# First-half Q and gate of a recurrent layer with a quantised feed-forward: prefix product in four column strips of one PSUM bank, four banks for the steps, statistics in two pieces, loads in another order

**Profiler page.** The page is one execution under the profiler, slowest core; times in us unless marked ns, Lnnn a source line. Parts: engine busy times, 40 slices in busy tenths (PEclk is TensorE's granted clock), DMA queues, the critical chain, the costliest instruction groups (busy, mean ns, idle before and its releaser), DMA issues.

```text
span 5855.1 us, 80388 instructions; the slowest of 8 cores (5823.6 to 5855.1 us)
## 1 busy us (share of the span) xinstructions
PE 5288.9 (90%) x26296; PEld 2452.9 (42%) x26296; DVE 2934.7 (50%) x4333; ACT 2254.5 (39%) x3324; POOL 1133.8 (19%) x1508
## 2 busy tenths in 40 slices
PE   5888896578999955899999999998999999999998
PEld 3333342234444422344444444443454444544444
DVE  4334353753444637647667677676533333332331
ACT  4444344234111443346666566555421221212210
POOL 0111045420111554101111111111111111211111
PEclk9998898789999977999999999999999999999999
DMA  6787666664999766546666666688588887888876
GB/s 166 111 127 132 114 161 192 166 183 143 222 241 239 191 191 178 159 155 202 203 192 202 199 201 203 183 236 213 168 235 238 223 234 232 238 238 227 231 216 187
DMA packets 423015, 1137.82 MB, mean 194 GB/s; under 512 B 41680, under 2 KB 189136, under 8 KB 398032
## 3 DMA queue, kind: packets, MB, share of 16 engines
q1 hardware_dynamic: 171216, 704.78, 39.9%
q0 software_dynamic: 214528, 394.34, 31.3%
q10 hardware_dynamic: 36864, 33.57, 1.8%
HBM read 1057.02 MB, written 192.94 MB: 213 GB/s over the span
## 4 chain that ended last, share of the span: by engine, by line
PE 66%; DMA 13%; DVE 8%; issue 6%; ACT 6%; POOL 1%; ACTq 0%; DVEq 0%; SPq 0%; POOLq 0%
PE ps L1751 26%; PE ps L1685 21%; PE ps L1501 11%; DMA ab<-w 5%; PE ps L1558 3%; DMA wq<-qo 2%; DMA wq<-fo 2%; DVE t L894 2%; PE ps L1646 2%; ACT junk L1221 2%; DMA xs<-xr 1%; PE ps L1492 1%; DVE y L898 1%; ACT ab L1255 1%; DVE bst L725 1%
## 5 line engine op out<-in xcount | busy, mean ns | idle before, releaser
L1685 PE MATMUL ps<-wf,xset 128*128 128x512 fp8e4 x7168 | 1573.4, 382 | 38.9 <-DVE ps L992 25.9
L1751 PE MATMUL ps<-wf,sl 128*128 128x512 fp8e4 x7168 | 1583.8, 379 | 0.0
L1501 PE MATMUL ps<-xn,wr 128*128 128x512 bf16 x6144 | 1404.1, 391 | 133.2 <-ACT gst L1236 47.1
L1685 PEld LDWEIGHTS ps<-wf,xset 128*128 128x128 f16 x7168 | 702.4, 98 | 892.4 <-issue 70.7
L1751 PEld LDWEIGHTS ps<-wf,sl 128*128 128x128 f16 x7168 | 691.9, 98 | 792.9
L1501 PEld LDWEIGHTS ps<-xn,wr 128*128 128x128 bf16 x6144 | 610.5, 100 | 916.4 <-issue 249.7
L1359 ACT ACTIVATE g<-ps,E 128x512 f32<-128x512 f32 x512 | 347.3, 678 | 531.5 <-PE ps L1685 401.3
L584 POOL DMA_DIRECT2D hTM<-ht x256 | 142.7, 557 | 1551.6 <-ACT ht L1367 1492.3
L1447 ACT ACTIVATE sg<-ps,E 128x512 f32<-128x512 f32 x128 | 86.2, 687 | 922.2 <-PE ps L1751 877.8
L1255 ACT ACTIVATE ab<-ab 128x1024 f32<-128x1024 f32 x256 | 269.8, 1054 | 406.6 <-DMA ab<-w 398.1
L1386 ACT ACTIVATE sl<-ps 128x1024 f16<-128x1024 bf16 x256 | 260.2, 1023 | 368.5 <-PE ps L1646 368.5
(11 more groups left out here) (168 smaller groups left out, 4672.1 us busy)
## 6 DMA issues: line engine op xcount, KB each, us to landing
wf<-wq SPq DMA_DIRECT2D x672, 512.0 KB, 5.3
ab<-w SPq DMA_DIRECT2D x256, 512.0 KB, 5.0
fw<-w SPq DMA_DIRECT2D x72, 1024.0 KB, 11.4
xs<-xr SPq DMA_DIRECT2D x64, 1024.0 KB, 7.4
hTM<-ht POOLq DMA_DIRECT2D x256, 256.0 KB, 4.5
hs<-hTM POOLq DMA_DIRECT2D x128, 512.0 KB, 8.8
bw<-w SPq DMA_DIRECT2D x56, 1024.0 KB, 7.1
pf<-xpref POOLq DMA_DIRECT2D x96, 512.0 KB, 13.1
```

Source lines behind the costliest of these rows:

```text
L1501: mm = b.matmul(ps[bank][:, :], wr[r % 6][:, 128 * dc:128 * dc + 128], xn_at(dc, n), start=(dc == 0), stop=(dc == 15))
L1685: mm = b.matmul(bk(g, PROD_BANK[pi])[:, :], set_at(k, pi)[:, 256 * kc + 128 * g:256 * kc + 128 * g + 128], wf[r % 8][:, 512 * kc:512 * kc ...
L1751: mm = b.matmul(bk(g, PROD_BANK[pi])[:, :], a[:, 256 * kc + 128 * g:256 * kc + 128 * g + 128], wf[2 + r % 6][:, 512 * kk:512 * kk + 512], ...
```

**Old kernel.**

| what | value |
|---|---|
| time, 3 runs | median 6070.1 us (5858.11 to 6472.68) |
| the profiled execution | 5856.89 us; span of its slowest core 5855.1 us |
| granted TensorE clock, mean of a core | 0.954 to 0.957 |
| TensorE, VectorE, ScalarE busy over the span | 90%, 50%, 39% |
| TensorE busy in 30 to 60, 60 to 90, 90 to 120 us | 7.63, 21.39, 28.01 us of 30 each |
| TensorE busy in 120 to 700 us | 492.1 us of 580 (sum of seven stretches) |
| granted clock in 120:180, 400:500, 600:700 us | 0.94, 0.90, 0.85 |
| the same in 700:800, 800:900 us | 0.98, 1.00 |
| TensorE's waits in 120 to 720 us | gate evictions 47.1 us, Q evictions 31.9 us, BASE 4.9 us |
| prefix matmuls | 384, 86.8 us busy, mean 379 ns |
| VectorE, two tiles of x, from one statistics start to the next pair's | 10.1 us (64.40 to 74.50) |
| VectorE, from ScalarE's last sums to BASE complete | 5.3 us (259.30 to 264.61) |
| projection matmuls of the first 830 us | 2397, 575.6 us busy, mean 403 ns |

**Reference program.**

```python
def recurrent(x, Wq, Wv, Wg, Wo, beta, ln_g, ln_b):       # x normalised over its 2048 columns first
    q, v = x @ Wq, x @ Wv                                  # 16 heads of 128
    lam = sigmoid(beta)                                    # one decay per head
    states[t] = lam * states[t - 1] + v[t]                 # along the sequence of 16384 tokens
    y = layernorm(q * states) * ln_g + ln_b
    return (y * silu(x @ Wg)) @ Wo
# s = recurrent(xn, ...);  g = silu(ffn(xn, w1, w2)), ternary weights;  result: x + s * g
```

**Patch.**

- The four prefix products of a tile write four strips of 32 partitions of bank 4, each from its own strip of 32 columns of TensorE (BASE is padded with zeros to 32 columns). Before, they wrote 16 partitions in each of four banks.
- The freed banks let the steps of Q and gate of the first half rotate over four banks (0, 1, 5, 6), and a step waits for the eviction of the step four before it, not two.
- ScalarE takes the statistics of the first of its two tiles behind step 20 + 4g and of the second behind step 21 + 4g, with the eviction between them.
- The identity is loaded first, the other constants after four tiles of x; the second to sixth weight load wait for the first normalised tile of x, the first prefix loads for the tenth. The powers of lambda are taken later.
- The mean over the prefix sum is taken with one reduction and one small matmul with a constant matrix (`same`, ones where row and column agree modulo 32); the transposes are 4 of 128 columns and not 16 of 16.

```diff
+QBANK = (0, 1, 5, 6)
...
-        zb = at("zb", 2048, BF16, OST + 8192)
+        zb = at("zb", 512, BF16, OST + 8192)
+        same = at("samesb", 128, F32, OST + 12288)
...
-        L512 = small("L512", 64)
-        BASE = [small(f"BASE{i}", 64, BF16) for i in range(2)]
-        zT = small("zT", 256, BF16)
+        BASE = [small(f"BASE{i}", 128, BF16) for i in range(2)]
+        zT = small("zT", 512, BF16)
...
+        L512 = at("L512", 64, F32, OSM + spot[0])
...
@@ -333,9 +337,12 @@
 
 
         def sync(b):
-            for dst, src in ((iota, iota_i), (beta, beta_i), (lng, lng_i), (lnb, lnb_i)):
-                b.dma_start(out=dst[:, :], in_=src).then_inc(CL.sem, CL.up(k=16))
-            b.dma_start(out=idb[:, :], in_=idb_i).then_inc(CL.sem, CL.up("all", k=16))
+            b.dma_start(out=idb[:, :], in_=idb_i).then_inc(CI.sem, CI.up("id", k=16))
+
+            def load_consts():
+                for dst, src in ((iota, iota_i), (beta, beta_i), (lng, lng_i), (lnb, lnb_i)):
+                    b.dma_start(out=dst[:, :], in_=src).then_inc(CL.sem, CL.up(k=16))
+                b.dma_start(out=same[:, :], in_=same_i).then_inc(CL.sem, CL.up("all", k=16))
 
             def load_x(i):
...
@@ -383,6 +390,8 @@
                 return (w, g - 1) if g else (0, 31)
 
             for i in range(16):
+                if i == 4:
+                    load_consts()
                 load_x(i)
             for hf in range(2):
                 if hf == 1:
@@ -494,6 +503,8 @@
             def load_pref(i):
                 if i >= 8:
                     b.wait_ge(T.sem, T.at("pt", i - 8))
+                elif i == 0:
+                    b.wait_ge(S.sem, S.at("xn", 9))
                 elif i >= 4:
                     b.wait_ge(S.sem, S.at("xn", 13))
                 k = NPT - 1 - i
@@ -536,6 +547,8 @@
                 b.tensor_tensor(t1[u % 3][:, :], y_at(c, n), tok(sumy, n), ALU.subtract).then_inc(G.sem, G.up("t1", hf, u))
 
             for r in range(6):
+                if r == 1:
+                    b.wait_ge(S.sem, S.at("xn", 0))
                 load_w(r)
             for i in range(8):
                 load_pref(i)
@@ -686,17 +699,22 @@
             b.memset(ones[:, :], 1.0).then_inc(V.sem, V.up())
             b.memset(cons[:, 0:1], LN_EPS).then_inc(V.sem, V.up())
             b.memset(cons[:, 1:2], 0.0).then_inc(V.sem, V.up("init"))
-            b.wait_ge(CL.sem, CL.at("all"))
-            b.wait_ge(S.sem, S.at("lnl"))
-            b.tensor_scalar(lnl[:, :], lnl[:, :], -1e4, None, ALU.max).then_inc(V.sem, V.up())
-            own()
-            b.tensor_scalar(expb[:, :], lnl[:, :], iota[:, 0:1], None, ALU.mult).then_inc(V.sem, V.up())
-            own()
-            for jj in range(4):
-                b.scalar_tensor_tensor(PW[:, 16 * jj:16 * jj + 16], lnl[:, :], 128.0 * jj, expb[:, :], ALU.mult, ALU.add
-                                       ).then_inc(V.sem, V.up())
-                b.tensor_scalar(L512[:, 16 * jj:16 * jj + 16], lnl[:, :], 512.0, None, ALU.mult
-                                ).then_inc(V.sem, V.up("pwarg"))
+            for p in range(2):
+                b.memset(BASE[p][:, :], 0.0).then_inc(V.sem, V.up("basez"))
+
+            def powers():
+
+                b.wait_ge(CL.sem, CL.at("all"))
+                b.wait_ge(S.sem, S.at("lnl"))
+                b.tensor_scalar(lnl[:, :], lnl[:, :], -1e4, None, ALU.max).then_inc(V.sem, V.up())
+                own()
+                b.tensor_scalar(expb[:, :], lnl[:, :], iota[:, 0:1], None, ALU.mult).then_inc(V.sem, V.up())
+                own()
+                for jj in range(4):
+                    b.scalar_tensor_tensor(PW[:, 16 * jj:16 * jj + 16], lnl[:, :], 128.0 * jj, expb[:, :], ALU.mult, ALU.add
+                                           ).then_inc(V.sem, V.up())
+                    b.tensor_scalar(L512[:, 16 * jj:16 * jj + 16], lnl[:, :], 512.0, None, ALU.mult
+                                    ).then_inc(V.sem, V.up("pwarg"))
 
...
                                     ALU.mult).then_inc(V.sem, V.up("base", g))
                 own()
                 b.tensor_tensor(PW[:, :], PW[:, :], L512[:, :], ALU.mult).then_inc(V.sem, V.up())
 
             for i in range(0, 16, 2):
                 x_pair(i)
+            powers()
             for g in range(NG_PREF):
                 pref_group(g)
             b.wait_ge(T.sem, T.at("pz", NG_PREF - 1))
-            for k in range(4):
-                own()
-                b.reduce_sum(zsum[0:16, k:k + 1], ps[4 + k][0:16, :], AX.X).then_inc(V.sem, V.up())
             own()
-            b.reduce_sum(zsum[0:16, 4:5], zsum[0:16, 0:4], AX.X).then_inc(V.sem, V.up())
-            own()
-            b.tensor_scalar(zsum[0:16, 4:5], zsum[0:16, 4:5], 1.0 / D, None, ALU.mult).then_inc(V.sem, V.up())
+            b.reduce_sum(zsum[:, 0:1], ps[4][:, :], AX.X).then_inc(V.sem, V.up("zsum"))
+            b.wait_ge(T.sem, T.at("zmean"))
+            b.tensor_scalar(zsum[:, 1:2], ps[7][:, 0:1], 1.0 / D, None, ALU.mult).then_inc(V.sem, V.up())
             own()
             b.wait_ge(S.sem, S.at("psum", NG_PREF - 1))
-            for k in range(4):
-                b.tensor_scalar(zb[0:16, 512 * k:512 * k + 512], ps[4 + k][0:16, :], zsum[0:16, 4:5], None, ALU.subtract
-                                ).then_inc(V.sem, V.up("zb"))
+            b.tensor_scalar(zb[:, :], ps[4][:, :], zsum[:, 1:2], None, ALU.subtract).then_inc(V.sem, V.up("zb"))
             b.wait_ge(T.sem, T.at("ztr"))
-            b.tensor_copy(zT[:, :], ps[7][:, 0:256]).then_inc(V.sem, V.up("zT"))
+            b.tensor_copy(zT[:, :], psb[7][:, 0:512]).then_inc(V.sem, V.up("zT"))
 
             def w_mean(k):
...
@@ -1185,13 +1199,17 @@
             def own():
                 b.wait_ge(S.sem, S.n)
 
-            b.wait_ge(CL.sem, CL.at("all"))
-            b.activation(lam[:, :], beta[:, :], AF.Sigmoid).then_inc(S.sem, S.up())
-            own()
-            b.activation(lnl[:, :], lam[:, :], AF.Ln).then_inc(S.sem, S.up("lnl"))
-            b.wait_ge(V.sem, V.at("pwarg"))
-            b.activation(PW[:, :], PW[:, :], AF.Exp).then_inc(S.sem, S.up())
-            b.activation(L512[:, :], L512[:, :], AF.Exp).then_inc(S.sem, S.up("pw"))
+            def lambdas():
+                b.wait_ge(CL.sem, CL.at("all"))
+                b.activation(lam[:, :], beta[:, :], AF.Sigmoid).then_inc(S.sem, S.up())
+                own()
+                b.activation(lnl[:, :], lam[:, :], AF.Ln).then_inc(S.sem, S.up("lnl"))
+
+            def power_exps():
+                b.wait_ge(V.sem, V.at("pwarg"))
+                b.activation(PW[:, :], PW[:, :], AF.Exp).then_inc(S.sem, S.up())
+                b.activation(L512[:, :], L512[:, :], AF.Exp).then_inc(S.sem, S.up("pw"))
+
             eps = cons[:, 0:1]
 
             def x_norm(i):
...
@@ -1210,22 +1228,26 @@
                     b.activation(dst[:, :, 128 * m:128 * m + 128], bank8(2 + k if i < 16 else 4 + k), AF.Copy
                                  ).then_inc(S.sem, S.up("tev", i, k))
 
-            def pref_stats(g):
+            def pref_stats(g, jj):
                 p = g % 2
-                if g >= 2:
+                if g >= 2 and jj == 0:
                     b.wait_ge(V.sem, V.at("pvar", g - 2))
-                for jj in range(2):
-                    i = 4 * g + 2 + jj
-                    b.wait_ge(PF[i % 8].sem, PF[i % 8].at("p", i))
-                    own()
-                    b.activation(junk[:, :], pf[i % 8][:, :], AF.Copy, accum_out=psx[p][:, jj:jj + 1]).then_inc(S.sem, S.up())
-                    own()
-                    b.activation(junk[:, :], pf[i % 8][:, :], AF.Square, accum_out=psx[p][:, 2 + jj:3 + jj]
-                                 ).then_inc(S.sem, S.up("psum", g))
+                i = 4 * g + 2 + jj
+                b.wait_ge(PF[i % 8].sem, PF[i % 8].at("p", i))
+                own()
+                b.activation(junk[:, :], pf[i % 8][:, :], AF.Copy, accum_out=psx[p][:, jj:jj + 1]).then_inc(S.sem, S.up())
+                own()
+                b.activation(junk[:, :], pf[i % 8][:, :], AF.Square, accum_out=psx[p][:, 2 + jj:3 + jj]
+                             ).then_inc(S.sem, S.up("psum", g))
+
+            def pref_after(s):
+
+                if s >= 20 and s % 4 < 2 and (s - 20) // 4 < NG_PREF:
+                    pref_stats((s - 20) // 4, s % 4)
 
             def q_out(hf, s, c, n):
                 b.wait_ge(T.sem, T.at("mm", hf, Q, s))
-                b.activation(y_at(c, n), ps[s % 2 if hf == 0 else s % 4][:, :], AF.Copy).then_inc(S.sem, S.up("ev", hf, Q, s))
+                b.activation(y_at(c, n), ps[QBANK[s % 4] if hf == 0 else s % 4][:, :], AF.Copy).then_inc(S.sem, S.up("ev", hf, Q, s))
 
             def g_out(hf, s, c, n):
                 k = s % 8
@@ -1233,7 +1255,7 @@
                 b.wait_ge(T.sem, T.at("mm", hf, GG, s))
                 if i >= 8:
                     b.wait_ge(GS[k].sem, GS[k].at("g", (i - 8) // 64, (i - 8) % 64))
```

(49 more changed lines are left out.)

**Outcome.** Change in run time: -0.65%.

The changed kernel takes 0.9935 of the time of the kernel before, with a 95% interval of 0.9911 to 0.9959. Its two runs that count are 5819.95 and 5831.83 us; against the mean of the four of the kernel before (5858.11 to 5868.57 us, mean 5864.0) this is 38 us less, 24 to 52 by the interval. Runs in which the cores of one die (cores 0 to 3 or 4 to 7) show a lower clock than the others are left out, here and in the experiments, which is why the medians over all runs (5980.5 and 5867.4 us) tell nothing. The profiled execution took 5831.83 us, and its slowest core, core 0, has a span of 5829.6 us.

The account below looks back on a forecast made before the run. It took TensorE's wait for x at the start and its waits in the groups of four steps as the bounds; 27 us plus about 18 us made 45 us off 5857, so 5812 us, range 5765 to 5852.

Parts of the forecast that it names:

- The circle behind the eviction waits: Groups of four steps: the 79.0 us eviction wait moves to BASE, about 5 us; periods 21.5 us in Q, 22.8 in gate.
- The sum over the groups: Q and gate periods of 21.5 for 21.9 us and 22.8 for 23.8 us: about 18 us less over 24 groups.
- Clock: TensorE behind the wait for BASE, about 5 us: prefix product and next step run cold.
- Overlap of the strips: Prefix group: 3.62 us before, 0.9 us if all four strips run at once, put at 1.2 to 2 us.
- The slower outcome: Prefix group: strips don't overlap, 5 to 6 us cold, 48 us lost against 27 won, 5878 us; no separate chance given.
- The term that was mis-sized: Start of the kernel: first projection at about 40 us, not 68.61 us, taking 27 us off.
- the next 24 steps keep their pace: Steps after the first projection: their pace stays unchanged, so the 27 us taken off at the start remain.

**Why the prediction was right, and where one term was off.**

**The main cause.** The kernel became 38 us faster (ratio 0.9935) by two things of about equal size. The new order of the loads starts the prefix groups (the 16 prefix matmuls ahead of every fourth step) 17.4 us earlier on core 0; with the old order put back alone the first group came 18.5 us later. And from the first to the last of the 24 groups it takes 510.7 us and not 529.3, because the four products of a prefix tile run side by side in their strips; with all of them in one strip it took 568.3 us. The four banks, which were to take away the most visible wait of the profile before (79.0 us for evictions), gave nothing beside the other changes: with two banks put back alone it took 510.9 us.

**The circle behind the eviction waits.** The prediction said that the wait would not vanish but move to BASE (the weights that VectorE makes for the prefix product), about 5 us for each group, since a step, its eviction, the statistics, VectorE's chain and the prefix group form a loop. It moved: 124.7 us in 24 waits, 5.2 us each. It gave the period from group to group as 21.5 us in Q and 22.8 us in gate; the means are 21.5 and 22.75 us. When the statistics were taken two steps earlier the same 24 groups took 383.7 us, the starting state was done 130 us earlier in the mean of the cores, and the kernel took 5692 us, a ratio of 0.972 from one run. That shows that the loop, and not TensorE's work or the DMA queues, held the stage.

**The sum over the groups.** 18 us was forecast, 18.6 and 17.6 us were measured on two cores. It is small because large numbers stand against each other. The strips save 57.5 us against serial products at the place where the prefix group now stands, directly behind an idle stretch (5.55 us against 1.82 in the mean). The eviction between the two pieces of the statistics costs 21.8 us, as the run with one piece shows (488.9 us). That leaves 35.7 us, 17.1 us more than was measured. Before, the prefix group ran warm in 3.62 us, most often directly behind a step, so part of the 57.5 us only pays for the new place of the idle time; this last part is argued, as no run isolates it.

**Clock.** The forecast let the clock fall behind the wait as it did before, with the prefix product and the next step cold. It did: 0.86 and 0.90 granted from 400 to 600 us, 0.89 to 0.90 from 180 to 400 us where the kernel before had 0.94 to 0.97, and weight loads every 0.43 us in the step behind the group. This agrees with the Trainium skill, TensorE: Matmul & The Clock Gate, "Why this matters for your kernels", which advises against idle gaps between bursts of matmuls; with the statistics two steps earlier, when the waits were down to 32.9 us in all, the granted clock was 0.97 to 1.00 on the same core.

**Overlap of the strips.** The prediction took 1.2 to 2 us for the prefix group. It measured 1.18 to 1.90 us behind idle time, and 1.05 us warm with the statistics two steps earlier, where the four-bank form took 3.62 us warm. The same page of the Trainium skill, TensorE: Matmul & The Clock Gate, Part 3 on packing small matmuls, states 2.38 times for three column tiles of 32; here four strips gave 3.4 times warm (3.62 to 1.05) and 3.0 times behind idle time, in the mean of the groups (5.55 to 1.82). The slower outcome that the prediction named, strips that don't overlap and 5878 us, is what the run with all products in one strip shows: 5887 us.

**The term that was mis-sized.** The prediction took 27 us off at the start, from a first projection at about 40 us. It began at 53.3 us, 16.4 us ahead of the kernel before on the same core, and 17.4 us were left at the first group. The step that failed was "two VectorE pairs of some 10 us and the turning of the tiles then let the projections begin". There are three pairs: ScalarE normalises tile 4 of x before it evicts tile 3, and tiles 4 and 5 are loaded into buffers that tiles 0 and 1 hold until they are normalised, while the DMA queues are busy only 0.19 of the time from 20 to 28 us. With the eviction of tile 3 put first, the projections began at 42.2 us, close to the 40 forecast, yet the first group gained only 3.6 us. So the second half of the step, "the next 24 steps keep their pace", would not have held for a start at 40 us either: these steps took 107.9 us from a start at 53.3 us and 115.4 us from one at 42.2, as TensorE then waited 6.9 us for the next block of x and not 2.2, and ran three steps behind that wait in 12.4 us and not 10.5. With the term at the 17 us that it measured the sum would have been 35 us; 38 us was measured. The forecast of 45 us less lies inside the interval (24 to 52), but this one of its two terms was 10 us too large.

**What to carry to other kernels.**

A wait that tops the list is worth only what lies between it and the next one on the same circle. Before giving an engine more buffers, add up the whole loop from one product to the next (step, eviction, statistics, scaling, product) and compare it with the engine's own work; if the loop is longer, start its first link earlier: statistics taken two steps earlier gave 127 us here, where four banks gave none. A short operation placed directly behind an idle stretch can pay the low clock (1.90 us and not 1.05 in most groups), and work put between two links of the loop is paid at each turn (0.95 us for the one eviction between the sums).

**What the runs showed of the hardware.**

Four products of 32 output rows each, from 128 partitions of different moving data, into four strips of one bank ran at 3.4 times the speed of one after another when warm (1.05 and 3.62 us for 16), and at 3.0 times behind idle stretches, in the mean (1.82 and 5.55 us). With most of the waits gone (statistics two steps earlier), the casting loads of the prefix tiles filled the DMA queues (share 1.04, 169 to 179 GB/s, the casting queue at 96.6% of 16 engines), at a lower rate in bytes written than the 273 GB/s that the loads of x, with one casting weight load among them, reached at the start at a queue share of 1.00. The Trainium skill, TensorEngine Tiling (Array Packing), "Key Properties", states that changing the tiling mode drains the engine. Here no idle time shows for it: in the run with two banks the matmul behind a strip group starts 1.83 us after the group's start, while the group's own 1.90 us still run, and in the warm groups 0.98 us after the start.
